# Decoder layer on one core: a new order for the preparation, ternary weights made in the first slot and kept in DRAM

## The edit

The first loads are x of job 0, the weights of its q and k, x of job 1, then the other six weights, and the feed-forward weights after those. The second loads of both chains go behind the stack transfers of job 0. The four q and k tiles of job 0 come before the bias products, the magnitudes and the ternary work. VectorE makes the ternary weights between the row maxima of slot 0, as float16; two transposing transfers turn them in place of the 32 transposes on TensorE and the copies out of PSUM; ScalarE widens W_proj's for the table product, which TensorE makes in slot 1, and VectorE copies it out in slot 1. The mask tables are made before slot 2. The turned weights are stored in DRAM after slot 1 and loaded again into buffers of the feed-forward part. The core of the diff:

```diff
@@ -119,13 +120,20 @@
         @block.sync
         def _(sp):
             att.load_first(sp)
-            prep.load_weights(sp)
-            att.slots(lambda s: att.sync(sp, s), -3, -1)
+            prep.load_weights(sp, 0, 2)
+            att.slots(lambda s: att.sync(sp, s), -3, -2)
+            prep.load_weights(sp, 2, 8)
+            att.slots(lambda s: att.sync(sp, s, loads=False), -2, -1)
+            prep.load_ffn(sp)
             att.await_primed(sp, 1)
-            att.slots(lambda s: att.sync(sp, s), -1, 0)
+            att.slots(lambda s: att.sync(sp, s, loads=False), -1, 0)
+            att.load_second(sp)
             att.await_primed(sp, 8)
+            att.slots(lambda s: att.sync(sp, s, prep.turn_made), 0, 1)
+            att.slots(lambda s: att.sync(sp, s), 1, 2)
+            prep.store_made(sp)
             att.load_context(sp)
-            att.slots(lambda s: att.sync(sp, s), 0, LAST)
+            att.slots(lambda s: att.sync(sp, s), 2, LAST)
             mlp.load_first(sp)
             mlp.sync(sp, -1)
             att.slots(lambda s: att.sync(sp, s), LAST, LAST + 2)
@@ -135,9 +143,8 @@
         @block.gpsimd
         def _(pool):
             prep.constants(pool)
-            att.slots(lambda s: att.gpsimd(pool, s), -3, -2)
-            att.slots(lambda s: att.gpsimd(pool, s, prep.bo_done), -2, -1)
-            att.slots(lambda s: att.gpsimd(pool, s), -1, LAST)
+            att.slots(lambda s: att.gpsimd(pool, s, prep.bo_done), -3, 0)
+            att.slots(lambda s: att.gpsimd(pool, s), 0, LAST)
             mlp.gpsimd(-1)
             att.slots(lambda s: att.gpsimd(pool, s), LAST, LAST + 2)
             mlp.steps(pool, mlp.gpsimd)
...
+            att.slots(att.scalar, -1, 0)
             prep.magnitudes(act)
-            att.slots(att.scalar, -1, 0)
+            att.slots(att.scalar, 0, 1)
             prep.projection_out(act)
-            att.slots(att.scalar, 0, LAST)
+            att.slots(att.scalar, 1, LAST)
             mlp.scalar(-1)
             att.slots(att.scalar, LAST, LAST + 2)
...
+            att.prime_queries(dve, att.odd, 0, prep.consts)
             att.slots(att.vector, -2, -1)
             prep.weights_low(dve)
-            prep.ternary(dve)
-            att.slots(att.vector, -1, 0)
+            att.slots(lambda s: att.vector(s, late=True), -1, 0)
+            prep.bias_out(dve)
+            prep.mask_out(dve)
+            att.prime_values(dve, att.even)
+            att.prime_queries(dve, att.even, 1, prep.consts)
+            att.prime_values(dve, att.odd)
+            att.prime_queries(dve, att.odd, 1, prep.consts)
+            att.slots(lambda s: att.vector(s, prep.ternary, first=True), 0, 1)
+            att.slots(lambda s: att.vector(s, prep.tables_out), 1, 2)
             prep.mask_tables(dve)
-            prep.tables(dve)
-            prep.ternary_out(dve)
-            prep.tables_out(dve)
-            att.prime_values(dve, att.even)
-            att.prime_queries(dve, att.odd, 0, prep.consts)
-            att.prime_queries(dve, att.even, 1, prep.consts)
-            att.prime_queries(dve, att.odd, 1, prep.consts)
-            att.prime_values(dve, att.odd)
-            att.slots(att.vector, 0, LAST)
+            att.slots(att.vector, 2, LAST)
             mlp.vector(-1)
             att.slots(att.vector, LAST, LAST + 2)
             mlp.steps(dve, mlp.vector)
...
             prep.turn_weights(pe)
+            att.slots(att.tensor, -3, 0)
+            prep.bias_products(pe)
+            prep.mask_products(pe)
             prep.total(pe)
-            att.slots(att.tensor, -3, 0)
-            prep.mask_products(pe)
-            prep.turn_ternary(pe, att.even.qk_lo)
-            prep.table_products(pe)
-            prep.await_tables(pe)
-            att.slots(att.tensor, 0, LAST + 2)
+            att.slots(att.tensor, 0, 1)
+            prep.await_masks(pe)
+            att.slots(lambda s: att.tensor(s, prep.table_products), 1, 2)
+            att.slots(att.tensor, 2, LAST + 2)
             mlp.steps(pe, mlp.tensor)
 
 
...
         maskc2 = sb("maskc2", [P, 2, 2, HALF])
         ident2 = sb("ident2", [P, 2, 2, HALF])
+        identO = sb("identO", [P, P])
+        held_late = sb("held_for_outputs", [P, PREPARED_LATE])
         wnat = sb("wnat", [P, 8, KT, D])
-        wout = sb("wout", [P, 2, KT, D])
-        wpT32 = wnat[:, 0:4].rearrange("p w k d -> p (w k) d")
+        wpT = sb("wpT_made", [P, FT, D], F16)
+        neg = sb("neg", [P, F * KT])
+        cntW = sb("cntW", [P, 1])
+        tern = wnat[:, 0:4].rearrange("p w k d -> p (w k d)").bitcast(F16).rearrange("p (n e) -> p n e", n=2)
         lnB = wnat[:, 4:6].rearrange("p w k (a c) -> p (w k a) c", c=P)
-        identO = sb("identO", [P, P])
+        wfcT = wnat[:, 6:8].rearrange("p w k d -> p (w k d)").bitcast(F16)
+        wout = neg[:, 0:2 * KT * D].rearrange("p (n k d) -> p n k d", n=2, k=KT)
+        wpT32 = neg[:, :].rearrange("p (t d) -> p t d", t=FT)
...
 
 
         ORDER = (SQ, SK, SV, XQ, XK, XV, SO, XO)
         TURN = (6, 7, 0, 1, 2, 3, 4, 5)
-        PROJECTION = (6, 0)
-
-        def load_weights(sp):
-            for n, w in enumerate(ORDER):
+
+        def load_weights(sp, first, last):
+            for n in range(first, last):
+                w = ORDER[n]
                 sp.dma_start(wnat[:, w], ins.weights[w].rearrange("(m p) i -> p m i", p=P)).then_inc(w_in[n], 16)
+
+        def load_ffn(sp):
             sp.dma_start(fnat[:, 0], ins.Wfc.rearrange("(t p) d -> p t d", p=P)).then_inc(f_in, 16)
             sp.dma_start(fnat[:, 1], ins.Wp.rearrange("(t p) h -> p t h", p=P)).then_inc(f_in, 16)
-            sp.dma_start(lnb_col[:, :], ins.lnb.rearrange("(t p) -> p t", p=P), allow_slow_non_contiguous=True).then_inc(lnb_in, 16)
+            sp.dma_start(lnb_col[:, :], ins.lnb.rearrange("(t p) -> p t", p=P), allow_slow_non_contiguous=True).then_inc(f_in, 16)
+
+        def turn_made(sp):
+
+            sp.wait_ge(tern_done, 1)
+            sp.dma_start(wfcT.rearrange("p (a s) -> p a s", s=P), tern[:, 0], transpose=True).then_inc(made_turned, 16)
+            sp.wait_ge(tern_done, 2)
+            sp.dma_start(wpT[:, :, :].rearrange("p t (m s) -> p (t m) s", s=P), tern[:, 1], transpose=True).then_inc(made_turned, 16)
+
+        def store_made(sp):
+            sp.wait_ge(made_turned, 32)
+            sp.dma_start(wfc_dram, wfcT).then_inc(made_stored, 16)
+            sp.dma_start(wp_dram, wpT[:, :, :].rearrange("p t d -> p (t d)")).then_inc(made_stored, 16)
+            sp.wait_ge(made_stored, 32)
 
...
                 last.then_inc(w_T, 1)
+
+        def bias_products(pe):
             pe.wait_ge(w_lo, 8)
             for n, wo in enumerate((SO, XO)):
                 for m, (a, wp) in enumerate(SPLITS):
                     for kt in range(KT):
-                        last = nc.tensor.matmul(bank[:, 0, n * D:(n + 1) * D], bvB[:, a, n * KT + kt], WT[:, wo, wp, kt],
+                        last = nc.tensor.matmul(bank[:, 3, n * D:(n + 1) * D], bvB[:, a, n * KT + kt], WT[:, wo, wp, kt],
                                                 start=(m == 0 and kt == 0), stop=(m == 2 and kt == KT - 1))
             last.then_inc(bo_mm, 1)
 
...
-            nc.vector.scalar_tensor_tensor(boB[:, :, :].rearrange("p n d -> p (n d)"), bank[:, 0, :], 1.0 / WS,
+            nc.vector.scalar_tensor_tensor(boB[:, :, :].rearrange("p n d -> p (n d)"), bank[:, 3, :], 1.0 / WS,
                                            boB[:, :, :].rearrange("p n d -> p (n d)"), ALU.mult, ALU.add).then_inc(bo_done, 1)
...
-        def ternary(dve):
-            dve.wait_ge(total_done, 1)
-            nc.vector.tensor_scalar(thr[:, :], bank[:, 0, 0:2], 1.0 / (F * D), GAMMA_EPS, ALU.mult, ALU.add).then_inc(gamma_done, 1)
-            dve.wait_ge(gamma_done, 1)
-            nc.vector.tensor_scalar(nthr[:, :], thr[:, :], -0.5, None, ALU.mult).then_inc(thr_done, 1)
-            dve.wait_ge(thr_done, 1)
-            nc.vector.tensor_scalar(thr[:, :], thr[:, :], 0.5, None, ALU.mult).then_inc(thr_done, 1)
-            dve.wait_ge(thr_done, 2)
-            for n in range(2):
+        def ternary(dve, m):
+
+            by_t, by_k = "p (t k c) -> p k t c", "p (k t c) -> p k t c"
+            if m == 1:
+                dve.wait_ge(total_done, 1)
+                nc.vector.tensor_scalar(thr[:, :], bank[:, 2, 0:2], 1.0 / (F * D), GAMMA_EPS, ALU.mult, ALU.add).then_inc(thr_done, 1)
+                dve.wait_ge(thr_done, 1)
+                nc.vector.tensor_scalar(nthr[:, :], thr[:, :], -0.5, None, ALU.mult).then_inc(thr_done, 1)
+                dve.wait_ge(thr_done, 2)
+                nc.vector.tensor_scalar(thr[:, :], thr[:, :], 0.5, None, ALU.mult).then_inc(thr_done, 1)
+                dve.wait_ge(thr_done, 3)
+            if m in (1, 3):
+                n = m // 2
                 wait(dve, tern_done, n)
                 nc.vector.tensor_scalar(neg[:, :], fnat[:, n], nthr[:, n:n + 1], None, ALU.is_lt).then_inc(neg_done, 1)
```

(139 more changed lines are left out.)

63 lines of the change are left out of this document (17 added, 46 removed).

## The computation

```python
x = x + attn(_layernorm(x), Wq, bq, Wk, bk, Wv, bv, Wo, bo)            # softmax(Q K^T / 4) V, then Wo
x = x + xattn(_layernorm(x), ctx, mask, ...)                           # the same with K, V of ctx; scores where mask == 0 are 1e-9
def _absmean_core(W):
    gamma = jnp.mean(jnp.abs(W)) + EPS
    Ws = W / gamma
    Wq = jnp.sign(Ws) * jnp.minimum(jnp.round(jnp.abs(Ws)), 1.0)       # -1, 0, 1
    return (Wq, gamma)
h = jnp.einsum('btd,hd->bth', _layernorm(x), absmean(W_fc))            # W_fc: 1024 x 256
h = jax.nn.gelu(h, approximate=False)
h = layernorm(h, ln_w, ln_b)
x = x + jnp.einsum('bth,dh->btd', h, absmean(W_proj))                  # W_proj: 256 x 1024
```

## The kernel as it stood

| what | before |
|---|---|
| time, median of 3 runs | 2367.21 us (2365.73 to 2368.36) |
| profiled execution: time; its span | 2370.91 us; 2369.1 us |
| PE, DVE, ACT, POOL busy over the span | 92%, 82%, 67%, 44% |
| PE, DVE busy in 20 us from 20 to 40 | 10.91, 12.93 us |
| PE, DVE busy in 20 us from 60 to 80 | 10.71, 13.94 us (granted clock 0.76) |
| PE, DVE busy in 20 us from 80 to 100 | 13.98, 12.56 us (granted clock 0.62) |
| PE, DVE busy in 20 us from 120 to 140 | 17.07, 17.14 us (granted clock 1.00) |
| first correction of q and k of job 0 on DVE; last | 46.29 us; ends 53.1 us |
| four-part set of moments on DVE | 1.4 us and 0.4 us |
| thresholds of the ternary weights on DVE, three operations | 37.04 to 38.95 us |
| stack fills on DVE, each | 2.3 us |
| DVE's idle time between the row maxima of slot 0 | 0.7 to 2.0 us each, 6 in number |
| copy of 128x1024 out of PSUM on ACT | 1.0 us |
| stack transfer, issue to landing (median) | 2.7 us |

### Profiler output for the unedited kernel

The page is one execution under the profiler, slowest core; times in us unless marked ns, Lnnn a source line. Parts: engine busy times, 40 slices in busy tenths (PEclk is TensorE's granted clock), DMA queues, the critical chain, the costliest instruction groups (busy, mean ns, idle before and its releaser), DMA issues.

```text
span 2369.1 us, 70234 instructions
## 1 busy us (share of the span) xinstructions
PE 2183.7 (92%) x29033; PEld 1449.4 (61%) x29033; DVE 1933.5 (82%) x3903; ACT 1596.8 (67%) x2354; POOL 1044.4 (44%) x849
## 2 busy tenths in 40 slices
PE   4689999999999999999999999999967999999999
PEld 2356656656665666566566656655544777777776
DVE  5788888888888888888888888887745788887887
ACT  3377666667666666666666666665535878778786
POOL 2144443454444344444434444454224554555543
PEclk9799999999999999999999999999978999999999
DMA  4567666676666667666666766676422333333332
GB/s 129 117 151 175 156 144 155 145 158 157 157 153 152 155 140 159 157 160 153 154 150 143 153 161 157 159 173 144 89 59 54 84 103 80 97 89 83 103 81 63
DMA packets 472860, 311.01 MB, mean 131 GB/s; under 512 B 288144, under 2 KB 423184, under 8 KB 472592
## 3 DMA queue, kind: packets, MB, share of 16 engines
q1 hardware_dynamic: 469488, 306.80, 55.0%
q10 hardware_dynamic: 3104, 0.34, 0.1%
HBM read 71.65 MB, written 50.33 MB: 51 GB/s over the span
## 4 chain that ended last, share of the span: by engine, by line
PE 65%; DVE 18%; ACT 7%; issue 7%; SPq 1%; DMA 1%; POOL 1%; DVEq 0%; ACTq 0%; POOLq 0%
PE product_bank L1106 14%; PE ybk L1434 9%; PE hbk L1458 9%; PE out_bank L1082 7%; PE tbk L1448 5%; ACT prob L811 4%; PE product_bank L1113 4%; PE score_bank L1030 4%; DVE out_bank L940 4%; PE score_bank L1049 3%; DVE odd_mx L906 3%; PE exp_bank L1067 3%; PE exp_bank L1030 3%; PE exp_bank L1167 3%; DVE att L955 2%
## 5 line engine op out<-in xcount | busy, mean ns | idle before, releaser
L811 ACT ACTIVATE prob<-exp_bank 128x1024 f32<-128x1024 f32 x512 | 523.1, 1022 | 254.6 <-PE exp_bank L1067 246.6
L735 POOL TENSOR_TENSOR xs<-xn,xs 128x1024 f16<-128x1024 f32 x64 | 136.3, 2130 | 638.8 <-ACT xs L835 638.8
L906 DVE TENSOR_REDUCE even_mx<-score_bank 128x8 f32<-128x1024 f32 x256 | 310.5, 1213 | 97.4 <-PE score_bank L1049 97.4
L906 DVE TENSOR_REDUCE odd_mx<-score_bank 128x8 f32<-128x1024 f32 x256 | 310.2, 1212 | 81.0 <-PE score_bank L1049 81.0
L801 ACT ACTIVATE qk<-product_bank,bcol 128x512 f16<-128x512 f32 x256 | 175.9, 687 | 232.0 <-PE product_bank L1106 228.7
L1458 PE MATMUL hbk<-wfcT,ffn_xhl 128*128 128x512 f16 x1024 | 264.5, 382 | 6.3 <-ACT hid L1355 3.4
L1418 DVE SCALAR_TENSOR_TENSOR ghl<-tbk,lnwc,ghl 128x512 f16<-128x512 f32 x256 | 188.0, 735 | 100.3 <-ACT ghl L1349 100.3
L1434 PE MATMUL ybk<-wpT,ghl 128*128 128x256 f16 x2048 | 260.5, 273 | 0.8 <-DVE ffn_y L1403 0.7
L1434 PEld LDWEIGHTS ybk<-wpT,ghl 128*128 128x128 f16 x2048 | 197.8, 98 | 66.1 <-DVE ghl L1418 0.9
L1349 ACT ACTIVATE ghl<-tbk,lnwc 128x512 f16<-128x512 f32 x256 | 174.1, 681 | 68.1 <-PE tbk L1448 68.1
L940 DVE STREAM_TRANSPOSE out_bank<-out_bank 128x512 f32<-128x512 f32 x256 | 183.5, 717 | 24.8 <-PE out_bank L1082 24.7
(11 more groups left out here) (174 smaller groups left out, 4401.3 us busy)
## 6 DMA issues: line engine op xcount, KB each, us to landing
even_stk<-qk SPq DMA_DIRECT2D x384, 128.0 KB, 2.7
odd_stk<-qk SPq DMA_DIRECT2D x384, 128.0 KB, 2.8
x_scratch<-xn SPq DMA_DIRECT2D x64, 512.0 KB, 4.8
ctx_in<-in_ctx SPq DMA_DIRECT2D x32, 512.0 KB, 4.6
ffn_src<-x_scratch SPq DMA_DIRECT2D x32, 512.0 KB, 3.8
out<-ffn_y SPq DMA_DIRECT2D x32, 512.0 KB, 3.7
odd_src<-in_x SPq DMA_DIRECT2D x29, 512.0 KB, 5.4
even_src<-x_scratch SPq DMA_DIRECT2D x29, 512.0 KB, 5.5
```

The costliest lines, as they stand in the source:

```text
L735: nc.gpsimd.tensor_tensor(out, src, hi, ALU.subtract).then_inc(lo_ready, 1)
L811: act.activation(prob[:, p % 3], ebank[:, :, :], ACT.Exp, scale=EXP_SCALE).then_inc(b.exp_done, 1)
L906: dve.tensor_reduce(a.mx[:, g * H:(g + 1) * H].rearrange("p (r e j) -> p r e j", r=2, e=2)[:, :, eight], sbank[:, :, :].rearrange("p r (j ...
```

## On the chip

The edit hardly moved the run time (-0.47%).

The changed kernel takes 2356.53 us (median of 6 runs, 2356.12 to 2361.76) against 2368.40 us for the kernel before (6 runs, 2365.73 to 2372.49): 11.9 us less. The ratio is 0.9953, with a 95% interval of 0.9940 to 0.9966. The profiled execution took 2356.74 us, with a span of 2354.6 us (before: 2369.1 us).

A forecast was written before the change was run, and what follows sets the result against it. Only the preparation, first two or three slots and hand-over could move, with the transfer queue limiting the first scores. 32 us gained less 18 us given back is 14 us, so about 2352 us, range 2341 to 2362 us.

The forecast's parts named there:

- 18 us given back: Slots 0 to 2: sum of the predicted losses, 10 us in slot 0, 5 us in slot 1, 3 us before slot 2.
- 32 us before slot 0: Preparation: earlier second tile and q and k tiles give first scores at about 46 us, 32 us earlier.
- The row of transfers ahead of the first scores: Transfer queue before slot 0: ten stack transfers 6.6 us, the transposing one 3, four more 2.6, landing 2.7 us.
- 10 us given back in slot 0: Slot 0: 13 us more on VectorE against some 7 us idle, plus two transposing transfers of 3 us; 10 us taken.
- 5 us in slot 1: Slot 1: waits for the copy (1.9 us) and table products (5 us) and copies them out; 5 us lost.
- 3 us for the mask tables: Before slot 2: making the mask tables there adds 3 us.
- The reload of 1 MB: Before the feed-forward part: 1 MB loaded, issued over a slot early, should be hidden.
- The way to end slower: Slot 0 transfers and store waits hold the queue, weight loads the hand-over: over 35 us, about 2373 us; slower 0.06.

## Afterwards

### Why the prediction was right, and where its terms were off

Forecast were 2352 us, 2341 to 2362 us, by a gain of 32 us before the first slot of the attention loop less 18 us given back in it. (From the 2367.21 us that were known of the kernel before, this sum gives 2353 us.) Measured were 2356.53 us against 2368.40 us, a ratio of 0.9953 (0.9940 to 0.9966). The mechanism was right: a lead won in the preparation and partly given back in slots 0 to 2. The lead before slot 0 was 29.8 us, and 18.0 us were given back. That the second figure is met to the digit is luck: one of its three terms was 5.4 us too large, the other two together 5.4 us too small.

**The main cause.** The kernel is faster because the second input tile is no longer loaded behind all weights: VectorE stood 13.82 us for it, with everything behind that wait. Moving this load alone, in the kernel before, took 2359.88 us against 2370.17 us (ratio 0.9964), and its lead of 10.1 us at the first row maximum is still 9.3 us at the last attention slot. The rest of the change, with the old load order, takes 2366.07 us (ratio 0.9980): it leads by 21.7 us at the first row maximum, and by 2.8 us after slot 5. The prediction summed both in one term of 32 us and so missed that one part keeps what it gains and the other gives nearly all of it back.

**32 us before slot 0: 29.8 us, mis-sized by 2.** The second input tile was expected at about 9 us and its moments start at 10.37 us; the low parts of the attention weights were expected by 22 us and are done at 25.1 us. The step that was missed is a wait that the change makes: the load of the second layer norm's weights (4 KB, issued last at 6.76 us, landed at 16.2 us), which had a semaphore of its own before, was put on the semaphore of the bias loads, and VectorE stood 3.90 us for it. On a semaphore of its own the first maximum comes 2.1 us sooner. The row of transfers ahead of the first scores (6.6 + 3 + 2.6 + 2.7 us) held: issues from 32.37 to 44.75 us and landing at 47.8 us.

**10 us given back in slot 0: 4.6 us.** The prediction put 13 us of new VectorE work into a slot with 7 us of idle time, which is 6 us, and so left 4 us for the two transposing transfers in the queue. The slot is 23.6 us from first maximum to negation against 19.0 us. VectorE is busy for 22.3 us of it against 11.7 us: 10.7 us of new work, and its idle time fell from 7.4 to 1.3 us. So the work was over-sized (the thresholds cost 0.6 us here and not 1.8 us, the tables' columns 1.7 us and not 2.2 us), and the 4 us for the queue don't show in this slot. The transfers are issued from 67.60 us and land at 75.04 us, after the negation, and are paid for in slot 1.

**5 us in slot 1: 7.2 us.** The prediction named 1.9 us for widening the turned W_proj and 5 us for the table products, and took 5 us for them and the copies together without saying what would be hidden. Little is: the widening, which waits for the second transposing transfer, holds the first correction of q and k by 1.6 us, and the products and copies stand between two later corrections, with 3.96 us of waiting and then 1.7 us of copies. With the widening, the products and the copies left out, slot 1 gives back nothing.

**3 us for the mask tables: 6.2 us.** They take 5.2 us of VectorE: 16 operations of one column at 0.17 us each, and four casts, which together took 0.56 us in the kernel before and 2.21 us here, beside an addition on GpSimd. They stand between the moments and the next correction, where nothing covers them. The remaining 1 us isn't traced. Placed in the 7.2 us in which VectorE waits ahead of slot 0 for the stack transfers they cost nothing, slot 2 gives nothing back, and the kernel takes 2349.37 us (ratio 0.9919, 0.9902 to 0.9936). The term lacked the place of the work, not only its size.

**The hand-over.** The reload of 1 MB was expected to be hidden, and is: it has landed by 1749.1 us and is first read at 1782.7 us. The way to end slower, transfers and stores holding the queue by over 35 us, did not come; the queue stood 6 us behind the stores, and slot 2 without the mask tables shows no loss from it. But the queue matters where work is moved against it: with the ternary work done in one row before slot 0, the kernel takes 2366.22 us (ratio 0.9992), since the transposing transfers then stand behind stack transfers that start 6.8 us later.

Not followed further: 1.7 us of lead go in slot 5, where the first cross-attention is prepared, and another 1 us by slot 59. The kernel that differs only by the semaphore of the layer norm weights loses nothing in slot 5 (14.2 and 14.3 us of lead before and after it), so the 1.7 us need not belong to the change.

### What to carry to other kernels

Look first at the loads that an engine's first long wait names, and at what is queued ahead of them: one load moved ahead of the weights brought 8.5 us alone, where the whole change brought 11.1 us (both by ratios). Work moved out of a preparation into a pipelined loop is free only where the engine waits in the row that it is put into, so put it into a wait that the profile shows (7.2 us ahead of slot 0 took 5.2 us of tables for nothing), and not between two slots. See also what the transfer queue has ahead of the transfers that the moved work feeds: 11 us of ternary work, put ahead of slot 0, cost 9 us, nearly all of it that way. A load joined to another's semaphore is a new wait for everyone on it.

### What the runs showed of the hardware

**VectorE and GpSimd in one another's way.** Before slot 0 VectorE's two stack fills and GpSimd's subtraction and addition come together. The timeline of POOL of the changed kernel:

```profile
35.41 3.82 POOL L756 TENSOR_TENSOR xs<-xn,xs 128x1024 f16<-128x1024 f32 x1 [17.55 <-ACT xs L864]
39.20 4.38 POOL L780 TENSOR_TENSOR even_xb<-even_src,boB 128x1024 f32<-128x1024 f32 x1
43.54 2.34 POOL L780 TENSOR_TENSOR odd_xb<-odd_src,boB 128x1024 f32<-128x1024 f32 x1
```

The subtraction takes 3.82 us where the mean of its 64 is 2.17 us, and VectorE's second fill 4.12 us where the others take 2.3 us. The ends fit operations that don't overlap but take turns: first fill until 37.25 us, subtraction until 39.23 us, second fill until 41.39 us, addition until 43.58 us, each some 2.0 to 2.2 us after the one before. The Trainium skill, "SBUF — State Buffer", section "Who interferes with whom", states this as an exclusive lock of a shared port pair, held for the whole instruction by whichever comes first, where VectorE runs in a mode that uses both port pairs; the trace agrees. The lead lost little by it: the subtraction ends at 39.23 us and the transposing transfer behind it is issued at 39.26 us, but the queue was busy with stack transfers until 39.08 us, so at most 0.2 us. No run moved the fills. The four casts of the mask tables show the same: together 0.56 us in the kernel before, with no work on GpSimd beside them, 2.21 us in the changed kernel, where GpSimd works until 106.54 us and the second cast ends at 106.59 us, and 4.79 us ahead of slot 0, where its additions last until 45.30 us and the casts until 45.45 us.

**A small load can land later than a large one.** The 4 KB of layer norm weights took 9.5 us from issue to landing, and 10.0 us in the kernel before, while 512 KB of x took 4.0 us as the first load and 7.8 us as the fourth. The 4 KB go as single elements of 4 bytes, and beside large loads; no run tells which of the two makes them late.
